# A new fixed sequence of steps on five engines, and new PSUM banks for TensorE's steps

## The edit

Only the strings of ORDERS change, for all engines but the one that issues DMAs: the same steps, in another sequence, and other banks behind the @. Cut to the stretches at the start of attention and at the end of the program:

```diff
     "tensor": """
...
-        m1.wb2@3 m1.wb3@4 s0.xt@7 m1.wb4@6 m1.wb5@5 s0.q@7 m1.ub4@1 m1.ub5@2 s0.k@3 m1.ub6@4 m1.dn0@7 m1.dn1 s0.v@3
...
-        m1.wb9@6 m1.wb10@1 m1.ub9@2 m1.ub10@5 m1.dn4 m1.dn5 m1.dn6 m1.ub11@4 s0.a0@0 s0.a1@6 s0.a2@5 m1.ua11@2 s0.a3@1
...
-        s0.a12@6 s0.a13@3 s0.a14@5 s0.a15@1 m1.dn8 s0.a16@2 s0.a17@0 s0.a18@4 m1.ub12@6 s0.a19@3 s0.mx0@5 m1.dn9
-        m1.dn10 m1.dn11 m1.dn12 s0.b0@0 s0.b1@6 s0.a20@5 s0.a21@2 s0.a22@4 s0.b2@0 s0.b3@5 s0.b4@2 s0.a23@7 s0.b5@0
...
+        m1.ua4@6 m1.wb2@7 s0.xt@5 m1.ua5@1 s0.q@3 s0.k@5 m1.ua6@2 m1.dn0@0 m1.dn1 m1.dn2 m1.wb3@3 m1.wb4@7 m1.ub4@6
...
+        m1.dn3 m1.dn4 m1.ub9@1 m1.dn5 m1.wb10@2 s0.a0@1 s0.a1@4 m1.ua10@5 s0.a2@6 s0.a3@7 s0.a4@1 m1.wb11@4 s0.a5@5
...
+        s0.a11@3 s0.a12@6 m1.dn7 m1.dn8 s0.a13@1 s0.a14@2 s0.v@4 s0.a15@5 s0.a16@3 s0.a17@7 s0.a18@6 m1.dn9 s0.a19@1
+        s0.mx0@2 m1.dn10 m1.dn11 s0.a20@5 m1.dn12 s0.a21@7 s0.a22@2 s0.a23@3 s0.a24@6 s0.b0@0 s0.b1@0 s0.b2@4 s0.a25@7
...
-        s1.o11 s1.b26@5 s1.b27@0 s1.b28@2 s1.ot1@7 s1.ot2@4 s1.b29@5 s1.b30@0 s1.b31@2 c0.xt@7 s1.o12@5 s1.o13 s1.o14
-        s1.o15 c0.k@6 s1.ot3@7 s1.at@0 c0.r@1 s1.y@0 c0.v@2 c1.xt@7 c1.k@0 c1.r@1 c1.v@0""",
+        s1.o8@0 s1.o9 s1.o10 s1.b28@2 c0.xt@1 s1.b29@6 s1.b30@4 s1.b31@2 s1.o11 s1.o12@6 s1.o13 s1.o14 s1.o15 s1.ot1@7
+        s1.ot2@4 s1.ot3@5 s1.at@2 s1.y@3 c0.k@2 c0.r@1 c0.v@0 c1.xt@1 c1.k@7 c1.r@6 c1.v@7""",
     "scalar": """
...
-        s1.b25 s1.o2 s1.b26 s1.b27 s1.b28 s1.b29 s1.b30 s1.b31 c0.xt s1.o3 c0.k c0.sq s1.at c0.r c1.xt c1.k c1.sq c1.r""",
+        s1.b25 s1.b26 s1.b27 s1.b28 s1.b29 s1.b30 s1.b31 c0.xt s1.o2 s1.o3 s1.at c0.r c0.k c0.sq c1.xt c1.k c1.sq c1.r""",
     "vector": """
...
-        s1.mx3 s1.ot0 c0.set s0.y s0.ao c0.ni c0.si s1.ot1 c0.mx s1.ot2 s1.ot3 s1.y c0.y s1.ao c1.ni c0.no c1.si c0.yn
-        c1.mx c1.y c1.no c1.yn""",
+        s1.a62 s1.a63 s1.mx3 s0.y s1.ot0 s0.ao c0.ni c0.si c0.mx s1.ot1 s1.ot2 s1.ot3 s1.y s1.ao c1.ni c1.si c0.y
+        c0.no c1.mx c0.yn c1.y c1.no c1.yn""",
```

More of the change, by code:

```diff
@@ L31 @@
     "gpsimd": """
[L32 to L36, removed]
@@ L37 @@
-    "scalar": """
[L38 to L50, removed]
-        s1.b25 s1.o2 s1.b26 s1.b27 s1.b28 s1.b29 s1.b30 s1.b31 c0.xt s1.o3 c0.k c0.sq s1.at c0.r c1.xt c1.k c1.sq c1.r""",
@@ L52 @@
-    "tensor": """
[L53 to L63, removed]
-        m1.wb2@3 m1.wb3@4 s0.xt@7 m1.wb4@6 m1.wb5@5 s0.q@7 m1.ub4@1 m1.ub5@2 s0.k@3 m1.ub6@4 m1.dn0@7 m1.dn1 s0.v@3
-        m1.wb6@0 m1.wb7@1 m1.dn2 m1.ua6@6 m1.ua7@5 m1.ua8@0 m1.ub7@6 m1.dn3 m1.ua9@2 m1.ua10@4 m1.ub8@5 m1.wb8@0
-        m1.wb9@6 m1.wb10@1 m1.ub9@2 m1.ub10@5 m1.dn4 m1.dn5 m1.dn6 m1.ub11@4 s0.a0@0 s0.a1@6 s0.a2@5 m1.ua11@2 s0.a3@1
-        s0.a4@3 s0.a5@0 s0.a6@6 s0.a7@5 m1.ua12@2 s0.a8@1 m1.wb11@4 m1.wb12@3 s0.a9@2 m1.dn7 s0.a10@0 s0.a11@4
-        s0.a12@6 s0.a13@3 s0.a14@5 s0.a15@1 m1.dn8 s0.a16@2 s0.a17@0 s0.a18@4 m1.ub12@6 s0.a19@3 s0.mx0@5 m1.dn9
-        m1.dn10 m1.dn11 m1.dn12 s0.b0@0 s0.b1@6 s0.a20@5 s0.a21@2 s0.a22@4 s0.b2@0 s0.b3@5 s0.b4@2 s0.a23@7 s0.b5@0
[L70 to L85, removed]
-        s1.o11 s1.b26@5 s1.b27@0 s1.b28@2 s1.ot1@7 s1.ot2@4 s1.b29@5 s1.b30@0 s1.b31@2 c0.xt@7 s1.o12@5 s1.o13 s1.o14
-        s1.o15 c0.k@6 s1.ot3@7 s1.at@0 c0.r@1 s1.y@0 c0.v@2 c1.xt@7 c1.k@0 c1.r@1 c1.v@0""",
@@ L88 @@
-    "vector": """
[L89 to L92, removed]
-        m0.rs g1.so m0.ro0 m0.ro1 m0.ro2 m0.bo0 m0.ro3 m0.bo1 m0.bo2 g1.no g1.ao m0.bo3 m0.hi0 m1.ni m0.hi1 m0.hi2
-        m0.bo4 m0.bo5 m1.si m0.hi3 m0.bo6 m0.bo7 m0.hi4 m0.hi5 m1.rs m1.ro0 m1.ro1 m1.ro2 m1.ro3 m0.hi6 m0.bo8 m0.bo9
-        m0.bo10 m0.bo11 m0.hi7 m0.hi8 m0.hi9 m0.bo12 m0.hi10 m0.hi11 m0.hi12 m0.no m1.bo0 m0.ao s0.ni m1.bo1 m1.bo2
-        s0.si m1.bo3 m1.hi0 m1.hi1 s0.qr s0.qs m1.bo4 m1.hi2 m1.hi3 m1.hi4 m1.bo5 m1.bo6 m1.bo7 m1.bo8 m1.hi5 m1.hi6
-        m1.bo9 m1.bo10 m1.hi7 m1.hi8 m1.hi9 s0.v s0.a0 s0.a1 s0.a2 s0.a3 m1.bo11 s0.a4 s0.a5 s0.a6 s0.a7 s0.a8 s0.a9
-        s0.a10 s0.a11 s0.a12 s0.a13 s0.a14 s0.a15 m1.hi10 m1.bo12 m1.hi11 s0.mx0 m1.hi12 s0.a16 s0.a17 s0.a18 m1.no
-        s0.a19 m1.ao s1.ni s0.a20 s0.a21 s0.a22 s1.si s0.a23 s0.a24 s0.a25 s0.a26 s0.a27 s0.a28 s0.a29 s0.a30 s0.a31
-        s0.a32 s0.mx1 s0.a33 s0.a34 s0.a35 s1.qr s1.qs s0.a36 s0.a37 s0.a38 s0.a39 s0.a40 s0.a41 s0.a42 s0.a43 s0.a44
-        s0.a45 s1.v s0.a46 s0.a47 s0.a48 s0.a49 s0.a50 s0.a51 s0.mx2 s0.a52 s0.a53 s0.a54 s0.a55 s0.a56 s0.a57 s0.a58
-        s0.a59 s0.a60 s0.a61 s0.a62 s0.a63 s1.a0 s1.a1 s1.a2 s1.a3 s0.mx3 s1.a4 s1.a5 s1.a6 s1.a7 s1.a8 s1.a9 s1.a10
-        s0.ot0 s1.a11 s1.a12 s1.a13 s1.a14 s1.a15 s1.a16 s1.a17 s1.mx0 s1.a18 s1.a19 s1.a20 s1.a21 s0.ot1 s1.a22
-        s1.a23 s1.a24 s1.a25 s1.a26 s1.a27 s1.a28 s0.ot2 s1.a29 s1.a30 s1.a31 s1.a32 s1.a33 s1.mx1 s1.a34 s1.a35
-        s1.a36 s1.a37 s1.a38 s1.a39 s1.a40 s1.a41 s1.a42 s1.a43 s1.a44 s1.a45 s1.a46 s1.a47 s1.a48 s1.a49 s1.a50
-        s1.a51 s1.mx2 s1.a52 s0.ot3 s1.a53 s1.a54 s1.a55 s1.a56 s1.a57 s1.a58 s1.a59 s1.a60 s1.a61 s1.a62 s1.a63
-        s1.mx3 s1.ot0 c0.set s0.y s0.ao c0.ni c0.si s1.ot1 c0.mx s1.ot2 s1.ot3 s1.y c0.y s1.ao c1.ni c0.no c1.si c0.yn
-        c1.mx c1.y c1.no c1.yn""",
@@ new lines @@
+        x0.set g0.set g0.ni g1.ni g0.own0 g0.qs g0.own1 g1.qs m0.set g0.to0 g0.to1 g0.no m0.ni g1.to0 g1.to1 g1.no
+        m0.wg0 m0.wg1 m1.ni m0.wg2 m0.wg3 m0.wg4 m0.wg5 m0.wg6 m0.wg7 m0.wg8 m0.wg9 m0.wg10 m0.wg11 m0.wg12 s0.set0
+        s0.set1 m0.no s0.ni m1.wg0 m1.wg1 s0.set2 m1.wg2 s0.kr s0.ks m1.wg3 m1.wg4 m1.wg5 m1.wg6 m1.wg7 m1.wg8 m1.wg9
+        s0.set3 s0.set4 m1.wg10 m1.wg11 m1.wg12 s0.set5 s0.mx0 m1.no s1.ni s0.mx1 s1.kr s0.set6 s1.ks s0.mx2 s0.mx3
+        s1.mx0 s1.mx1 s1.mx2 s1.mx3 s0.no c0.ni s1.no c1.ni c0.no c1.no""",
@@ new lines @@
+    "scalar": """
+        g0.xt g0.vf0 g0.vf1 g0.ln g1.xt g0.q g0.k g0.kt g1.q g0.G0 g0.G1 g0.D g0.ga g1.vf0 g1.vf1 g1.ln g0.H g1.ga
+        g0.eL0 g0.eL1 g1.k g0.st0 g1.G0 g0.eL2 g0.eL3 g1.G1 g0.pt0 g0.pt1 g1.kt g1.D g0.st1 g0.pt2 g0.pt3 g1.H g1.st0
+        g1.eL0 m0.set g1.eL1 g0.ont g1.eL2 g1.pt0 g0.y g1.eL3 g1.pt1 g1.pt2 g1.pt3 g1.st1 m0.xt m0.le g1.ont c0.set
+        m0.fi0 m0.fi1 g1.y m0.wt m0.fi2 m0.fi3 m0.fi4 m0.wc0 m0.wc1 m0.wc2 m0.th0 m0.th1 m0.th2 m0.fi5 m0.fi6 m0.fi7
+        m0.wc3 m0.wc4 m0.wc5 m1.xt m0.th3 m0.th4 m0.th5 m0.wc6 m0.wc7 m0.fi8 m0.th6 m0.fi9 m1.le m0.th7 m0.th8 m0.wc8
+        m0.fi10 m0.wc9 m0.fi11 m0.wc10 m0.th9 m0.th10 m0.wc11 m0.wc12 m0.fi12 m0.th11 m0.th12 m0.y m1.fi0 m1.fi1
+        m1.fi2 m1.wt m1.th0 m1.th1 m1.wc0 m1.fi3 s0.xt m1.wc1 m1.wc2 s0.set s0.q s0.k s0.qp m1.th2 m1.th3 m1.fi4 s0.kp
+        m1.wc3 m1.fi5 m1.wc4 m1.fi6 m1.fi7 m1.th4 m1.wc5 m1.th5 m1.th6 m1.wc6 m1.wc7 m1.th7 m1.fi8 m1.fi9 m1.wc8
+        m1.th8 m1.th9 m1.fi10 m1.wc9 m1.wc10 m1.wc11 m1.fi11 m1.fi12 m1.wc12 m1.th10 m1.th11 m1.th12 m1.y s0.b0 s0.b1
+        s0.b2 s0.b3 s0.b4 s0.b5 s1.xt s1.q s1.qp s1.k s1.kp s0.b6 s0.b7 s0.b8 s0.b9 s0.b10 s0.b11 s0.o0 s0.b12 s0.b13
+        s0.b14 s0.b15 s0.b16 s0.b17 s0.b18 s0.b19 s0.b20 s0.o1 s0.b21 s0.b22 s0.b23 s0.b24 s0.b25 s0.b26 s0.b27 s0.b28
+        s0.b29 s0.b30 s0.b31 s1.b0 s0.o2 s1.b1 s1.b2 s1.b3 s1.b4 s0.o3 s1.b5 s1.b6 s1.b7 s1.b8 s1.b9 s1.b10 s1.b11
+        s1.b12 s1.b13 s1.b14 s0.at s1.o0 s1.b15 s1.b16 s1.b17 s1.b18 s1.b19 s1.b20 s1.b21 s1.b22 s1.b23 s1.o1 s1.b24
+        s1.b25 s1.b26 s1.b27 s1.b28 s1.b29 s1.b30 s1.b31 c0.xt s1.o2 s1.o3 s1.at c0.r c0.k c0.sq c1.xt c1.k c1.sq c1.r""",
```

49 lines of the change are left out of this document (added).

## What the kernel has to compute

```python
# 1 gated slots: a scan over time with 64 slots a head, 4 heads
hk = hk * ge[:, :, None, :] + k_t[..., :, None] * s_t[..., None, :]
p = softmax(einsum('bhk,bhkm->bhm', q_t * scale, hk))
hv = hv * ge[..., :, None] + s_t[..., :, None] * v_t[..., None, :]
o_t = einsum('bhm,bhmv->bhv', p, hv)          # then rms norm, @ Wo
# 2 experts: 8 (two of them weighted, all computed) and one shared
h = silu((x @ w1 + b1) * (x @ w3 + b3));  out = h @ w2 + b2
# 3 softmax attention, 16 heads of 8
attn = softmax(einsum('bqhd,bkhd->bhqk', q, k) / sqrt(8)); out = (attn @ v) @ W_out + b_out
# 4 channel mix
xr = mu_r * x + (1 - mu_r) * x_prev; xk = mu_k * x + (1 - mu_k) * x_prev
out = sigmoid(xr @ W_r.T) * (relu(xk @ W_k.T) ** 2 @ W_v.T)
```

## Baseline

| | before |
|---|---|
| median of 3 runs | 367.62 us (367.6 to 376.98) |
| profiled execution, span of the slowest core | 363.4 us |
| spans of the eight cores | 348.4 to 363.4 us |
| granted TensorE clock by core | 0.843 to 0.914 |
| PE / DVE / ACT / POOL busy | 320.4 / 251.9 / 170.8 / 108.3 us |
| TensorE clock in the profile's 40 slices, in tenths | 9967888657857888888689988799999999999956 |

### One profiled run, no edit

How to read it: one execution, slowest core, us unless ns; L and a number is a source line. 1 busy time by engine, 2 the same in 40 slices (tenths; PEclk the granted TensorE clock), 3 DMA queues, 4 the chain that set the end, 5 groups by cost and what they waited for, 6 DMA issues and landing times. The chain is left out here.

```text
span 363.4 us, 5373 instructions; the slowest of 8 cores (348.4 to 363.4 us)
## 1 busy us (share of the span) xinstructions
PE 320.4 (88%) x1826; PEld 182.2 (50%) x1826; DVE 251.9 (69%) x634; ACT 170.8 (47%) x266; POOL 108.3 (30%) x115
## 2 busy tenths in 40 slices
...
PEclk9967888657857888888689988799999999999956
...
DMA packets 15307, 11.56 MB, mean 32 GB/s; under 512 B 5610, under 2 KB 14653, under 8 KB 14704
## 3 DMA queue, kind: packets, MB, share of 16 engines
...
## 5 line engine op out<-in xcount | busy, mean ns | idle before, releaser
L1110 DVE TENSOR_REDUCE sa_maxima<-psum 128x1 f32<-128x512 f32 x128 | 79.1, 678 | 10.2 <-PE psum L1024 10.0
L984 ACT ACTIVATE sa_probs<-psum 128x1024 f32<-128x1024 f32 x64 | 61.2, 1034 | 26.8 <-PE psum L1040 26.7
L690 PE MATMUL psum<-me_xn_t,weights_up 128*128 128x512 f32 (+1 forms) x104 | 59.1, 705 | 0.0
L1040 PE MATMUL psum<-sa_q_rows,sa_k_rows 128*128 128x512 bf16 x128 | 36.9, 391 | 7.8 <-DMA sa_q_rows<-max_scratch 4.0
L618 POOL TENSOR_TENSOR me_weighed<-me_both,me_w_sb 128x512 f32<-128x512 f32 (+1 forms) x26 | 34.2, 1316 | 29.0 <-DVE me_both L778 10.1
L1024 PE MATMUL psum<-sa_k_rows,sa_q_rows 125*128 125x512 bf16 x128 | 37.4, 394 | 2.6 <-DMA sa_k_rows<-parts_scratch 2.0
L690 PEld LDWEIGHTS psum<-me_xn_t,weights_up 128*128 128x128 f32 (+1 forms) x104 | 21.0, 219 | 23.5 <-issue 21.2
L1054 PE MATMUL psum<-sa_probs,sa_v_one 128*32 128x512 f32 x256 | 30.6, 598 | 0.0
L786 DVE SCALAR_TENSOR_TENSOR me_hidden<-me_tanh,me_weighed 128x512 f32<-128x512 f32 (+1 forms) x26 | 21.5, 854 | 12.8 <-PE psum L710 3.7
L710 PEld LDWEIGHTS psum<-weights_down,me_hidden 128*128 128x128 f32 (+1 forms) x208 | 27.1, 207 | 5.0 <-issue 3.1
L710 PE MATMUL psum<-weights_down,me_hidden 128*128 128x128 f32 (+1 forms) x208 | 28.6, 295 | 1.0 <-DVE me_hidden L786 1.0
...
## 6 DMA issues: line engine op xcount, KB each, us to landing
...
weights_bias_qk<-in_L_attn_b_qkv SPq DMA_DIRECT2D x16, 0.1 KB, 1.6
```

The costliest lines, as they stand in the source:

```text
L690: pe.matmul(ps[0:size[n], :], up[k][:, n * P:n * P + size[n]], xn_t[:, g % 2, :], start=True, stop=True)\
L984: act.activation(probs[:, unit % UNITS, n % 4, :, :], c.banks.pair_at("s", "b", n, g), ACT.Exp)\
L1040: mm = pe.matmul(ps[:, a, :], k_rows[half % SLOTS][:, h % HALF, kb * P:(kb + 1) * P], q_rows[half % SLOTS][:, h % HALF, :], start=True, st ...
L1110: dve.tensor_reduce(maxima[:, g % 2, n:n + 1], c.banks.at("s", "a", n, g), AX.X, ALU.max)\
```

## Timing with the edit

The kernel now needs 6.5% less time.

The kernel after takes 347.09 us (median of 5 runs, 341.64 to 347.52) against 367.62 before (median of 5, 367.38 to 380.89): a ratio of 0.935, 95% interval 0.917 to 0.953. The prediction said 363.3 us, 356 to 370. The change itself moves steps on four engines, not five: the sequence of the engine that issues DMAs is the same in both kernels.

A forecast was written before the change was run, and what follows sets the result against it. Only waits, bank reuse and the clock could move the time, with TensorE busy all through 80 to 170 us and most of the rest. 2 + 0.7 + 0.8 + 0.8 = 4.3 us off gave 363.3 us, range 356 to 370.

The forecast's parts named there:

- the opening layer: First layer of the kernel: its steps are shuffled, no clear sign seen in the time, counted as 0.
- Keys directly behind queries, first score sooner: Sequence 0's attention: key matmul directly behind query matmul, so the split, store and reload chain opens earlier; 2 us off.
- The wait for the maxima: After the expert layer: TensorE's 3.16 us wait for first heads' maxima, with five more score matmuls ahead; 0.7 us off.
- Sequence 0's channel mix moved into the gap at the end: Before sequence 1's channel mix: sequence 0's channel-mix matmuls move into TensorE's 8.40 us idle gap; about 0.8 us off.
- 0.8 us more by a shorter half clock: At the end: shorter TensorE idle time removes some of the half clock that follows; 0.8 us more off.
- VectorE as the busiest engine from 170 to 260 us: Between 170 and 260 us TensorE stands still longest, busy 26.54 and 23.73 of 30 us, and VectorE takes over as busiest.

## Looking back

### Why the prediction was wrong

The main cause of the measured outcome, 367.62 to 347.09 us, is TensorE's granted clock in the first layer (gated slots). The new sequence keeps it at full; that is 12 to 13 of the 20.5 us. The figures are those of free cores, whose mean clock was at least 0.88; the others, in pairs, had been held for part of the time at a third level, 0.8125 of full speed.

Before, a free core ran 17 to 31 us of that layer at half clock (1.2 GHz). Between 44% and 80% of it was one stretch of 14 to 20 us that began at 63 to 69 us on all eight cores, inside a run of matmuls of 32 columns and with no wait in it. After, the clock stays at 1.00 up to 140 us on every core. The arithmetic closes: core 1 before ended the layer at 102.7 us with 17.1 us at half clock, 102.7 - 17.1 / 2 = 94.2; the other free cores come to 93.6 to 95.5 in the same way; after, with none, it is 95.0 to 95.5. That leaves nothing for shorter waits in this layer. On free cores the lead of the new kernel was 13.3 us at the end of this layer and 13.3 us at the end of the program.

That the order of steps makes the difference was tried both ways, and the first is the clean one. With three TensorE steps of the kernel before moved, so that wide matmuls stand inside the run of narrow ones, the stretch was gone and free cores ended 5.8 us earlier. With the narrow steps put back into one run in the kernel after, a stretch of 6.8 us came back and free cores ended 5.0 us later, 3.4 us of it by the clock of that stretch (there the clock fell within a wait of 1.87 us in the run, so this kernel alone doesn't separate the two); the time of the kernel, that of its slowest core, didn't move, 347.03 us against 347.09, the two timed in different sets of runs. With the new sequence up to the experts of sequence 0 and the old one behind, the kernel took 346.58 us. So the long stretch is explained by the narrow run, for about 6 of the 12 to 13 us. Which steps of the new first layer take away the other half-clock stretches (of 3 to 10 us, at 10 to 53 and at 95 to 106 us) was not tried one by one.

The step of the prediction that failed was the one that said of the opening layer that it was shuffled, with no clear sign, and counted 0. It measured 13.3 us on free cores. The page of the profile had the sign in its clock line, 5 to 7 tenths in seven of the first 13 slices with TensorE busy at 9, and the whole diff had the other half: g0.B2 and g0.B3, steps with matmuls of 256 columns, now stand between the narrow output steps of g0. A stage with TensorE busy all through (30.00 of 30 us at 50 to 80 us) was passed over as one where little can move, when part of its busy time was work made longer by a low clock.

Point by point:

- Keys directly behind queries, first score sooner, 2 us: 2.5 us were gained from the entry into attention to the first score, but not shown to be by this. The key matmul started 2.3 us after the entry and not 7.2, partly because TensorE was at half clock there for 7 us before; from the key matmul to the first score it then took longer, 24.7 us for 22.4. With the old sequence up to the experts of sequence 0, and the same new order of attention, only 1.0 us was gained. And it was given back: from the first score to the first exponential 25 us and not 21, with five more score matmuls and more expert work there.
- The wait for the maxima, 0.7 us less: on free cores 4.4 to 5.0 us before and 2.8 to 4.0 after, so the sign and about the size were right. The slowest cores show the opposite (3.16 and 3.84 us). It gained nothing, since the stretch that ends in it got 4 us longer.
- Sequence 0's channel mix moved into the gap at the end, 0.8 us, and 0.8 us more by a shorter half clock: the gap shrank from 8.40 to 3.16 us on the slowest core, but the key matmul still took 2.05 us, and from the last product with v to the last matmul of all it was about 23 us before and after. Neither term shows.
- These terms together: with the old sequence up to the experts of sequence 0 and the new one behind, free cores ended at 351.9 us against 352.1. The sum of 4.3 us was 0.2.
- VectorE as the busiest engine from 170 to 260 us, part of the reason to look there: true of 200 to 230 us (25.61 against 23.73 us) and not of 170 to 200 (16.93 against TensorE's 26.54).
- The experts, where nothing was counted. The 5.00 us of idle on free cores ahead of attention's first transpose is gone, and about 4 us from the first expert outputs to there. The prediction's rows came from the slowest core, where a low clock had hidden 1.5 us of that gap (3.46 us there).
- The range, 356 to 370, held only the size of waits. The clock could have been priced from the rows: on the slowest core 0.68 was granted from 50 to 110 us, with TensorE busy in all 60.

The rest, about 7.5 us, is the slowest core. All free cores gained 12 to 13 us (351.2 and 352.1 in two sets of the kernel before, 339.1 after); the time is that of the slowest, and in 22 of the 28 executions before with a record by core that was one of a pair at the low level, for some 160 us where a trace shows it. With the new sequence up to the experts of sequence 0 this happened in none of 13 executions of three kernels. That the pairs go with the sequence of the first two layers is shown; that the experts of sequence 0 decide it is likely, since the new first layer with old experts had them in 11 of 12. Which steps do it, and why a kernel that works faster is spared, stays open. The old first layer with the new experts of sequence 0 was not tried. Some 5 us of the rest are not explained at all: the kernel before took 367.62 us in the set of the result and 362.67 and 363.06 us in the two later sets.
